# Scan results, one-hots and an exponential factor held in PSUM instead of SBUF in a two-layer graph network

**Profile.** One profiled execution on the slowest core, in us unless ns is written; L12 is line 12 of the kernel. 1 busy time (PEld: TensorE's weight loads), 2 busy tenths in 40 slices (PEclk: granted clock), 3 DMA queues, 4 the chain that ended last, 5 costly groups with the idle time before them and its releaser, 6 DMA issues.

```text
span 4504.3 us, 61297 instructions
## 1 busy us (share of the span) xinstructions
PE 2982.0 (66%) x15384; PEld 2731.9 (61%) x15385; DVE 2460.7 (55%) x5289; ACT 614.6 (14%) x1493; POOL 3387.8 (75%) x3300
## 2 busy tenths in 40 slices
PE   4666666666666666666677777767767777777773
PEld 3555555555555555555666666666666666666663
DVE  6555555555555555555575555555555555555555
ACT  0000000000000000000121111111111111111111
POOL 7777777777777777777557777777777777777775
PEclk6555555555555555555576666776667667667665
DMA  5222222222222222222023233232223323323321
GB/s 134 40 38 39 39 39 38 39 38 39 38 39 39 38 39 38 38 39 39 17 62 64 61 64 64 62 63 64 63 62 64 64 61 64 64 61 64 64 59 23
DMA packets 402730, 232.19 MB, mean 52 GB/s; under 512 B 291876, under 2 KB 349957, under 8 KB 402054
## 3 DMA queue, kind: packets, MB, share of 16 engines
q0 software_dynamic: 103168, 107.50, 15.3%
q1 hardware_dynamic: 296694, 119.26, 10.2%
q10 hardware_dynamic: 2446, 1.76, 0.2%
HBM read 222.94 MB, written 5.30 MB: 51 GB/s over the span
## 4 chain that ended last, share of the span: by engine, by line
POOL 73%; issue 22%; DVE 2%; PE 1%; DMA 0%; ACT 0%; DVEq 0%; SPq 0%; POOLq 0%
POOL zring L473 73%; PE ps L775 0%; DVE arena L1269 0%; PE ps L716 0%; DVE hh L898 0%; DVE small L1152 0%; DMA big<-in_x_dram 0%; PE ps L878 0%; DVE small L1151 0%; DVE arena L1163 0%; POOL arena L487 0%; DVE arena L1132 0%; POOL arena L518 0%; DVEq L328 0%; DVE arena L1198 0%
## 5 line engine op out<-in xcount | busy, mean ns | idle before, releaser
L473 POOL DMA_INDIRECT zring<-xtab,srcT x1612 | 1660.9, 1030 | 500.5 <-issue 491.0
L473 POOL DMA_INDIRECT zring<-htab,srcT x1612 | 1634.1, 1014 | 511.2 <-issue 491.0
L716 PE MATMUL ps<-arena,big 128*128 128x32 f32 x3232 | 612.8, 358 | 568.3 <-DVE accB L1023 554.7
L716 PEld LDWEIGHTS ps<-arena,big 128*128 128x128 f32 x3232 | 588.7, 281 | 582.7 <-issue 582.6
L736 PE MATMUL ps<-ident,arena 128*128 128x2 f32 x1616 | 377.4, 355 | 461.9 <-DVE arena L994 461.9
L736 PEld LDWEIGHTS ps<-ident,arena 128*128 128x128 f32 x1616 | 360.0, 328 | 489.0 <-DVE arena L994 489.0
L716 PE MATMUL ps<-arena,zring 128*65 128x32 f32 x3232 | 395.5, 297 | 355.3 <-issue 216.7
L716 PEld LDWEIGHTS ps<-arena,zring 128*65 128x65 f32 x3232 | 370.8, 229 | 412.2 <-issue 412.2
L992 DVE TENSOR_TENSOR_SCAN arena<-neg,arena,ps 128x512 f32<-128x512 bf16 x402 | 514.3, 1279 | 64.4 <-PE ps L866 24.3
L994 DVE TENSOR_TENSOR_SCAN arena<-neg,arena 128x512 f32<-128x512 bf16 x404 | 518.9, 1284 | 14.4
L1251 DVE TENSOR_TENSOR big<-ps,zring 128x512 f32<-128x512 f32 x202 | 139.7, 692 | 680.6 <-DMA zring<-htab,srcT 680.6
(11 more groups left out here) (170 smaller groups left out, 2821.3 us busy)
## 6 DMA issues: line engine op xcount, KB each, us to landing
neg<-negd SPq DMA_DIRECT2D x808, 64.0 KB
big<-in_edge_attr_dram SPq DMA_DIRECT2D x202, 128.0 KB
zring<-xtab,srcT POOLq DMA_INDIRECT x1612, 2.5
zring<-htab,srcT POOLq DMA_INDIRECT x1612
arena<-in_edge_attr_dram SPq DMA_DIRECT2D x200, 128.0 KB, 2.7
big<-sdd SPq DMA_DIRECT2D x1, 3136.0 KB, 11.4
htab<-hh SPq DMA_DIRECT2D x7, 224.0 KB, 2.4
big<-in_x_dram SPq DMA_DIRECT2D x1, 1372.0 KB
```

The costliest lines, as they stand in the source:

```text
L473: g.indirect_dma_start(zz[k % NZ][:, s, 0:w], None, tab[:, :], bass.IndirectOffsetOnAxis(ap=srcT[:, k * SPC + s:k * SPC + s + 1], axis=0)) ...
L716: last = pe.matmul(bank(5 + s % 2, 0, NW)[0:rows_, :], lhs[b][:, s, 0:rows_], oh[s2][:, s, 0:NW], start=s < 2, stop=s >= SPC - 2)
```

**Starting point.**

| what | value |
|---|---|
| median of 3 runs | 4507.03 us (4497.14 to 4507.44) |
| the profiled execution | 4506.39 us, span of its trace 4504.3 us |
| GpSimd (POOL) busy | 3387.8 us (75%) |
| TensorE matmuls (PE) busy | 2982.0 us (66%), granted clock 0.599 on average |
| TensorE weight loads (PEld) busy | 2731.9 us (61%) |
| VectorE (DVE) busy | 2460.7 us (55%) |
| ScalarE (ACT) busy | 614.6 us (14%) |
| chain that ended last | POOL 73%, issue 22%, DVE 2%, PE 1% |

**Task.**

```python
# layer 0 (src, dst sorted by dst; n = 6250, D = 64)
e = leaky_relu((s_src[src] + s_dst[dst] + where(edge_types == 0, 5.0, 0.0)) / sqrt(D), 0.2)
exp_e = exp(e - segment_max(e, dst)[dst])
alpha = exp_e / (segment_sum(exp_e, dst)[dst] + 1e-9)
h_neigh = segment_sum((features @ W1_w.T + W1_b)[src] * alpha[:, None], dst)
h_out = leaky_relu(features + h_neigh + (features * h_neigh) @ W2_w.T + W2_b, 0.2)
# x = layernorm(x + h_out), then layer 1
h, eh = x @ W_fc.T, edge_h @ W_fcr.T
ex = exp(eh - segment_max(eh, dst)[dst])          # 206250 x 64
alpha = ex / segment_sum(ex, dst)[dst]
agg = segment_sum(alpha * (h[src] + eh), dst)
out = layernorm(x + relu(agg + h @ loop_W))       # h alone where a node has no edge
```

**Patch.** The results of the forward scans (`F`) are no longer in SBUF. In layer 0 they overwrite the scores in their PSUM bank, in layer 1 they go to bank 3. The carry from chunk to chunk is read from the last column of `M`. The four layer-0 one-hot buffers (`ohn`) are in PSUM bank 3. In layer 1 the product that forms the values reads the exponentials from PSUM bank 4, where TensorE turned them, and not the copy in SBUF. To make room, the turned maxima (layer 0) and the edge products by edge (layer 1) have one bank, 2, where they had banks 2 and 3. Semaphore waits follow from that: in layer 1 the edge products by edge stand at the end of TensorE's step, behind the sum of the previous chunk, and in layer 0 the exponents of the chunk at lag 4 are formed ahead of the scans.

```diff
-        F = [carve(CH) for _ in range(2)]
         M = [carve(CH) for _ in range(2)]
...
-        ohn = [carve(SPC * NW).rearrange("p (s w) -> p s w", w=NW) for _ in range(4)]
...
+        ohn = [bank(3, i * SPC * NW, (i + 1) * SPC * NW).rearrange("p (s w) -> p s w", w=NW) for i in range(4)]
...
                     pe.wait_ge(L["max_done"], k + 1)
-                    if late(m, k - 1):
-                        pe.wait_ge(s_exponent, k - 1)
+                    if late(m, k):
+                        pe.wait_ge(s_exponent, k)
                     for i in range(TPC):
-                        last = pe.matmul(bank(2 + s2, 2 * i, 2 * i + 2), M[s2][:, i * P:(i + 1) * P],
+                        last = pe.matmul(bank(2, 2 * i, 2 * i + 2), M[s2][:, i * P:(i + 1) * P],
                                          ident[:, 0:P:D], start=True, stop=True)
...
                     if late(m, k - 1):
-                        pe.wait_ge(L["fwd_done"], k - 1)
+                        pe.wait_ge(L["max_done"], k - 1)
...
                     pe.wait_ge(s_values, k + 1)
+                    pe.wait_ge(s_exp_out, k + 1)
                 sums(L, m, u, 4, V, 2, P)
...
                     if late(m, k):
                         pe.wait_ge(s_exp_out, k)
+                        pe.wait_ge(s_values, k)
...
-                k, _, _, s2, n2 = lagged(m, u, 2)
-                if live(m, k):
-                    if late(m, n2):
-                        pe.wait_ge(s_sum_h_eh, k - 1)
-                    for i in range(TPC):
-                        last = pe.matmul(bank(2 + s2, i * P, (i + 1) * P), edT[s2][:, i * P:(i + 1) * P], WRd[:, :], start=True, stop=True)
-                    last.then_inc(s_eh_by_edge, 1)
...
                     pe.matmul(bank(1), WRd[:, :], edT[s2], start=True, stop=True).then_inc(s_eh_turned, 1)
                 fac_products(L, m, u, 2)
+
+                k, _, _, s2, _ = lagged(m, u, 2)
+                if live(m, k):
+                    if late(m, k):
+                        pe.wait_ge(s_sum_h_eh, k)
+                    for i in range(TPC):
+                        last = pe.matmul(bank(2, i * P, (i + 1) * P), edT[s2][:, i * P:(i + 1) * P], WRd[:, :], start=True, stop=True)
+                    last.then_inc(s_eh_by_edge, 1)
...
-            def scans(L, m, u, lag, scores):
+            def scans(L, m, u, lag, scores, forward):
...
-                first = -BIG if isinstance(k, int) and k == 0 else F[1 - s2][:, CH - 1:CH]
+                prev = -BIG if isinstance(k, int) and k == 0 else M[1 - s2][:, CH - 1:CH]
...
-                dve.tensor_tensor_scan(F[s2], neg[s4][:, 0:CH], scores, first, ALU.add, ALU.max).then_inc(L["fwd_done"], 1)
+                dve.tensor_tensor_scan(forward, neg[s4][:, 0:CH], scores, prev, ALU.add, ALU.max).then_inc(L["fwd_done"], 1)
                 dve.wait_ge(L["fwd_done"], k + 1)
-                dve.tensor_tensor_scan(M[s2][:, ::-1], neg[s4][:, CH:0:-1], F[s2][:, ::-1], F[s2][:, CH - 1:CH],
+                dve.tensor_tensor_scan(M[s2][:, ::-1], neg[s4][:, CH:0:-1], forward[:, ::-1], -BIG,
                                        ALU.add, ALU.max).then_inc(L["max_done"], 1)
...
+                k, s4, _, s2, n2 = lagged(m, u, 4)
+                if live(m, k):
+                    dve.wait_ge(s_max_turned, k + 1)
+                    if late(m, n2):
+                        dve.wait_ge(s_exp, k - 1)
+                    dve.tensor_tensor(pd[:, s2 * SPC:(s2 + 1) * SPC], es[:, s4 * SPC:(s4 + 1) * SPC], bank(2, 0, SPC),
+                                      ALU.subtract).then_inc(s_exponent, 1)
+
                 k, _, _, s2, _ = lagged(m, u, 3)
                 if live(m, k):
                     dve.wait_ge(s_score_turned, k + 1)
                     if late(m, k - 1):
                         dve.wait_ge(s_max_turned, k - 1)
-                    scans(L, m, u, 3, bank(s2))
-
-                k, s4, _, s2, n2 = lagged(m, u, 4)
-                if live(m, k):
-                    dve.wait_ge(s_max_turned, k + 1)
-                    if late(m, n2):
-                        dve.wait_ge(s_exp, k - 1)
-                    dve.tensor_tensor(pd[:, s2 * SPC:(s2 + 1) * SPC], es[:, s4 * SPC:(s4 + 1) * SPC], bank(2 + s2, 0, SPC),
-                                      ALU.subtract).then_inc(s_exponent, 1)
+                    scans(L, m, u, 3, bank(s2), bank(s2))
...
-                    scans(L, m, u, 2, bank(1))
+                    scans(L, m, u, 2, bank(1), bank(3))
...
-                    dve.tensor_tensor(Y, bank(2 + s2), z[z8][:, 0:SPC * D], ALU.add).then_inc(s_sum_h_eh, 1)
+                    dve.tensor_tensor(Y, bank(2), z[z8][:, 0:SPC * D], ALU.add).then_inc(s_sum_h_eh, 1)
                     dve.wait_ge(s_exp_out, k + 1)
                     dve.wait_ge(s_sum_h_eh, k + 1)
-                    dve.tensor_tensor(V[s2][:, :, 0:D], V[s2][:, :, D:P], Y.rearrange("p (s c) -> p s c", c=D),
+                    dve.tensor_tensor(V[s2][:, :, 0:D], bank(4).rearrange("p (s c) -> p s c", c=D), Y.rearrange("p (s c) -> p s c", c=D),
                                       ALU.mult).then_inc(s_values, 1)
```

More of the change, by code:

```diff
@@ L756, in join_products @@
                 pe.wait_ge(L["fac_ready"], NCH)
-                pe.matmul(bank(7, 100, 101), pick[:, 0, :], F[(NCH - 1) % 2][:, CH - 1:CH], start=True, stop=True)
+                pe.matmul(bank(7, 100, 101), pick[:, 0, :], M[(NCH - 1) % 2][:, CH - 1:CH], start=True, stop=True)
                 pe.matmul(bank(7, 101, 102), pick[:, 1, :], bndM[:, (NCH - 1) % 2:(NCH - 1) % 2 + 1], start=True, stop=True).then_inc(L["join_product"], 1)
@@ L983, in _ @@
             dve.wait_ge(s_cont, 16)
-            def scans(L, m, u, lag, scores):
+            def scans(L, m, u, lag, scores, forward):
                 k, s4, n4, s2, n2 = lagged(m, u, lag)
                 dve.wait_ge(L[f"neg_loaded_{s4}"], (n4 + 1) * 32)
-                first = -BIG if isinstance(k, int) and k == 0 else F[1 - s2][:, CH - 1:CH]
+                prev = -BIG if isinstance(k, int) and k == 0 else M[1 - s2][:, CH - 1:CH]
                 if late(m, k - 1):
                     dve.wait_ge(L["bnd_done"], k)
-                dve.tensor_tensor_scan(F[s2], neg[s4][:, 0:CH], scores, first, ALU.add, ALU.max).then_inc(L["fwd_done"], 1)
+                dve.tensor_tensor_scan(forward, neg[s4][:, 0:CH], scores, prev, ALU.add, ALU.max).then_inc(L["fwd_done"], 1)
                 dve.wait_ge(L["fwd_done"], k + 1)
-                dve.tensor_tensor_scan(M[s2][:, ::-1], neg[s4][:, CH:0:-1], F[s2][:, ::-1], F[s2][:, CH - 1:CH],
+                dve.tensor_tensor_scan(M[s2][:, ::-1], neg[s4][:, CH:0:-1], forward[:, ::-1], -BIG,
                                        ALU.add, ALU.max).then_inc(L["max_done"], 1)
                 dve.wait_ge(L["max_done"], k + 1)
-                prev = -BIG if isinstance(k, int) and k == 0 else F[1 - s2][:, CH - 1:CH]
                 if late(m, n2):
```

**Estimate beforehand.** The prediction took GpSimd's gathers, 1612 per layer, to bound the kernel: 4507 us less 264 us of stretching plus 40 us that stays gives 4283 us. It predicted 4285 us, range 4255 to 4350 us.

**Outcome.** The edit saved 5.0% of the run time.

| | before | after |
|---|---|---|
| median | 4506.04 us (4 runs) | 4278.1 us (4275.95 to 4279.04, 4 runs) |
| ratio | 1 | 0.9496, 95% interval 0.9484 to 0.9507 |
| span of the trace | 4504.3 us | 4275.9 us |
| gathers of layer 0, busy, mean | 1660.9 us, 1030 ns | 1539.7 us, 955 ns |
| gathers of layer 1, busy, mean | 1634.1 us, 1014 ns | 1528.1 us, 948 ns |

The kernel is 5% faster. The page of the kernel after, its list of the costliest groups: line, engine, operation, names, shape and count, then busy us and mean ns, then the idle time before it and what ended it.

A forecast was written before the change was run, and what follows sets the result against it.

The forecast's parts named there:

- the two excluding each other: VectorE instructions with two SBUF inputs and GpSimd were said to exclude each other; a gather inside the backward scan takes 1.67 us.
- The gathers set the pace, with nothing behind them: Both chunk loops: GpSimd issues 1612 gathers per layer, one behind the other, waiting only about 0.30 us of issue between two.
- Stretching of 264 us: Gather time over 0.94 us each before the change: 145 us in layer 0 and 119 us in layer 1.
- 40 us stay: Estimated 15% of the gathers' stretching remaining, from one-hot builds that keep two SBUF inputs and some small operations.
- 11% of a scan: Estimated cost of one one-hot build on VectorE, 0.43 us against the scan's 1.28 us, squared.
- TensorE's new wait in layer 1: Edge products wait for the sum of the chunk before; some waiting allowed for in the upper half of the range.
- The strongest way to a slower kernel: Layer 1's single bank makes TensorE and VectorE take turns; step about 12.5 us, kernel near 4750 us; chance of slower 0.04.

**Why the prediction was right.**

**The main cause.** The kernel runs at the pace of GpSimd's 3224 gathers, and a gather that starts while VectorE runs an instruction with two tensor inputs in SBUF is held up until that instruction is over. The change moved one input of most such instructions to PSUM. In the trace before, all 294 gathers that start between 0.1 and 1.05 us after the start of a backward scan (two inputs in SBUF) are stretched, and after the change, with one input in PSUM, none of 346 is. The gathers took 227.2 us less (3295.0 us to 3067.8 us) and the kernel 227.9 us less (4506.0 us to 4278.1 us). With only the forward scan's result back in SBUF, and read from there by the backward scan, the kernel took 4473.2 us. With that result also written to SBUF, but the backward scan reading the scores in PSUM as its second input (so that its maxima are incomplete, at the same work), it took 4271.0 us. Those two kernels differ in one operand and by 202.2 us. So it is the place of the inputs, not of the output. The new order of the waits is in both kernels, and with all three placements back in SBUF and the new order kept, the kernel took 4483.0 us against 4500.9 us of before: the order, the banks and the backward scan's constant start value account together for that 0.4%.

The Trainium skill, page "SBUF — State Buffer", section "Who interferes with whom", says that an instruction of VectorE with at most one SBUF input, outside the modes that use two ports, does not contend with GpSimd, and that one with two SBUF inputs contends with a GpSimd instruction that reads SBUF. The trace agrees: a gather inside the backward scan takes 1.67 us with both inputs in SBUF and 0.94 to 0.95 us with one in PSUM. The prediction put it as the two excluding each other. The traces show that almost only the gather pays: VectorE's instruction is longer by at most 0.08 us, as the last section shows.

**The gathers set the pace, with nothing behind them: right.** The gaps between gathers were as long after the change as before (982.5 us against 981.9 us, all "issue"), so none waited for a ring buffer. The profile's waits for gathered rows on VectorE, after the change:

```profile
DVE big L1251 <- DMA zring<-htab,srcT: 577.4, 179, 4.5
...
DVE ts L1050 <- DMA zring<-xtab,srcT: 165.8, 132, 2.9
```

They were 680.6 us and 289.5 us before. VectorE gave up 123.7 us of its margin in layer 0 and 103.2 us in layer 1, about what the gathers gained there (121.2 us and 106.0 us). A margin that had been smaller than that would have ended the gain.

**Stretching of 264 us, of which 40 us stay: right in sum, with some luck in the parts.** Over 0.94 us the means after the change leave 1612 x 0.015 + 1612 x 0.008 = 37 us. But a gather that nothing holds takes 0.944 us before and 0.946 us after, and over 3224 gathers that alone is 12 us of the 264 us and 19 us of the 37 us. The stretched gathers have 251.6 us over 0.945 us before and 18.4 us after. So the stretching that stays is 18 us and not 40 us; both terms were too large, and the errors mostly cancelled. The instructions whose input moved cost 86.3 ns per gather in layer 0 and 52.4 ns in layer 1 before (what the gathers that start in them have over 0.945 us, spread over all gathers of the layer), 1612 x 0.1387 = 224 us, close to the gain of 227 us.

How I came to the 40 us was weaker still. I scaled the cost of the one-hot builds with the square of their length, to 11% of a scan. In layer 1 the unchanged build (L1240) cost 14.3 ns per gather before and 1.3 ns after, against 32.2 ns for the scan; in layer 0 the build (L1079) cost nothing before and 7.9 ns after. The cost of an instruction depends on where the gathers' starts fall against it, and in this kernel that isn't random: of the 404 backward scans of the kernel before, 145 have a gather start 0.30 to 0.45 us behind their own start, where evenly spread starts, one each 10.7 / 8 = 1.34 us, would give some 45 (an estimate). VectorE starts parts of its step when a chunk's last gathered row lands (its waits for them, 179 in layer 1 and 132 in layer 0, are above), so it runs at nearly fixed distances from the gathers. A gather stretched by the scan moves all later starts, and then they fall into the operations behind it. With the one-hots and the values' factor alone back in SBUF the kernel lost 16.6 us (20.2 us by the gathers' busy time), where the costs read before the change promised 57 us: the two products with the one-hots cost 14.7 ns per gather before and 1.4 ns when put back alone. With the forward scan alone back it lost 195.1 us, where they promised 168 us. That the shifted starts are the reason is read from the timelines and from these costs per gather; no run shifted the starts by themselves.

**TensorE's new wait in layer 1: there, and harmless.** I had allowed for it in the upper half of the range. The edge products by edge now wait for the sum of the chunk before. TensorE's waits in the profile, after the change:

```profile
PE ps L715 <- DVE accB L1023: 238.6, 77, 4.8
PE ps L867 <- DVE big L1251: 159.2, 115, 4.1
```

The second line is the new wait, 159.2 us. The wait ahead of the sums, the first line, was 693.3 us over both layers before. TensorE had idle time in the step, and the new wait used part of it. The strongest way to a slower kernel, a layer-1 step of about 12.5 us in which TensorE and VectorE take turns, did not come: a step took 10.1 us, and no gather waited for a buffer.

**What stays open.** With all three placements undone the kernel took 4483.0 us against 4500.9 us of before on the same chip, 0.4% less, and its gathers 16.9 us less. Order, banks and the scan's constant start value were not taken apart.

**What to carry to other kernels.**

Where GpSimd's gathers set the pace, look at the longest gather in the timeline and at what VectorE ran when it started. If that instruction reads two tensors from SBUF, moving one input to PSUM can give the whole stall back, even if the instruction itself gets no faster; its output may stay in SBUF. Begin with the longest such instruction, check that the engines behind the gathers have a margin larger than the gain, and don't add up the stalls of the short ones, since they depend on how their starts fall against the gathers, and a change elsewhere shifts that.

**What the runs showed of the hardware that I had not expected.**

A held-up gather ends a fixed time after the instruction that held it, not 0.94 us after it. In the kernel before, the gather at 1502.53 us ended at 1504.20 us, and the scan had ended at 1503.44 us: 0.76 us. Two more, from its timeline in both layers, end 0.75 us and 0.76 us after the scan:

```profile
1512.90 1.28 DVE L994 TENSOR_TENSOR_SCAN arena<-neg,arena 128x512 f32<-128x512 bf16 x1
1513.24 1.69 POOL L473 DMA_INDIRECT zring<-xtab,srcT  x1 [0.30 <-issue]
...
3513.41 1.28 DVE L994 TENSOR_TENSOR_SCAN arena<-neg,arena 128x512 f32<-128x512 bf16 x1
...
3514.10 1.35 POOL L473 DMA_INDIRECT zring<-htab,srcT  x1 [0.30 <-issue]
```

All 294 gathers that start 0.1 to 1.05 us after the start of such a scan end 0.75 to 0.76 us after its end; those held by the one-hots times exponentials, the layer-1 build of the one-hots or the product of the values (lines 1105, 1240 and 1254) end 0.81 to 0.83 us after it. So 0.94 - 0.76 = 0.18 us of a gather lie before the point at which a scan holds it (an estimate from these durations). It fits that the 99 gathers which start in the last 0.18 us of such a scan take at most 0.947 us. The forward scan reads its start value, one column, from SBUF as well as one of its two tensors, and stretched none, so that column doesn't count as a second input.

The opposite case is rare and cheap. In all six traces VectorE's instructions with two SBUF inputs are longer than usual, by 0.02 to 0.08 us, only where a gather starts between 0.02 us before and 0.08 us after their own start, and that gather takes its usual 0.94 to 0.95 us. In the kernel before, the product of the values took 0.73 us here and 0.69 us elsewhere:

```profile
3510.34 0.73 DVE L1254 TENSOR_TENSOR big<-big 128x512 f32<-128x512 f32 x1
3510.35 0.95 POOL L473 DMA_INDIRECT zring<-htab,srcT  x1 [0.30 <-issue]
```

Where the gather had started earlier than that, VectorE's instruction was not held: the products at 1505.61 us of the kernel with the one-hots in SBUF began inside a gather and took 0.49 us for the pair, as at 768.31 us, where they began before one.

The granted clock of TensorE in layer 0 is 0.50 in the trace of the kernel after, and 1.00 in that of the kernel with all three placements in SBUF. The matmuls of layer 0's sums took 297 ns on average in both. Each kernel's row of granted clock in 40 slices of its span, after and then all three in SBUF:

```profile
PEclk6555555555555555555576666766666666676765
```
```profile
PEclk9999999999999999999976656665665666565655
```

A difference in that row alone, here in the first half, did not show in the length of these matmuls. Why isn't shown.
